# SAGE self products issued between the adjacency products of the first quarter

## The diff under test

Inside the first quarter's loop over the tiles, `between(t)` is called ahead of each tile's two adjacency products. From tile 4 on, group `j` has its transposes issued ahead of tile 4 + 3j and its weight products ahead of tile 6 + 3j, for seven groups, up to tile 24. Buffers, banks, waits and VectorE's program stay as they were; the wait for the weights of layer 1 (`w1_ready`) now stands ahead of tile 4, and a group's weight products come ahead of the transposes of the next group.

```diff
-            def spmm(i, q, gi, hview, midway=None):
+            def spmm(i, q, gi, hview, midway=None, between=None):
...
                     if t == 10 and midway is not None:
                         midway()
+                    if between is not None:
+                        between(t)
                     for c in range(2):
                         ins = mm(ps[0:m1 - m0, bank + c, 0:hw], hview[:, t, :, :, :].rearrange("p g h f -> p (g h f)")[:, m0:m1],
                                  adj[:, t, QCOL[q] + c * hw:QCOL[q] + (c + 1) * hw], start=(t == 0), stop=(t == NT - 1))
...
-            def node_conv(i, wv, meanwhile=None):
+            def node_conv(i, wv, between=None):
                 for q in range(4):
-                    spmm(i, q, 0, H1, (lambda: node_tiles(i, q - 1, wv)) if q else None)
-                    if q == 0 and meanwhile is not None:
-                        meanwhile()
+                    spmm(i, q, 0, H1, (lambda: node_tiles(i, q - 1, wv)) if q else None, between if q == 0 else None)
                 node_tiles(i, 3, wv)
...
-            def self_product(layer, wv):
-
-                if layer == 0:
-                    pe.wait_ge(s["w1_ready"], 5)
-                idf = wreg[:, 288:416]
-
-                def transposes(j):
-                    k = 7 * layer + j
+            def self_product(layer, t):
+
+                wv = wreg[0:C, 3 * C * layer:3 * C * layer + C]
+                j, part = (t - 4) // 3, (t - 4) % 3
+                k = 7 * layer + j
+                if part == 0 and 0 <= j < 7:
+                    if k == 0:
+                        pe.wait_ge(s["w1_ready"], 5)
                     if k >= 2:
                         pe.wait_ge(s["self_evac"], k - 1)
-                    for t in range(4 * j, min(4 * j + 4, NT)):
-                        ins = nc.tensor.transpose(ps[0:C, 4 + k % 2, P * (t % 4):P * (t % 4) + P], hA[:, t, :], idf)
+                    for x in range(4 * j, min(4 * j + 4, NT)):
+                        ins = nc.tensor.transpose(ps[0:C, 4 + k % 2, P * (x % 4):P * (x % 4) + P], hA[:, x, :], wreg[:, 288:416])
                     ins.then_inc(s["tr_done"], 1)
-
-                transposes(0)
-                for j in range(7):
-                    k = 7 * layer + j
-                    if j < 6:
-                        transposes(j + 1)
+                if part == 2 and 0 <= j < 7:
                     pe.wait_ge(s["tr_evac"], k + 1)
-                    for t in range(min(4, NT - 4 * j)):
-                        ins = mm(ps[:, 6 + k % 2, C * t:C * t + C], turned(k)[:, t * P:t * P + P], wv, start=True, stop=True)
+                    for x in range(min(4, NT - 4 * j)):
+                        ins = mm(ps[:, 6 + k % 2, C * x:C * x + C], turned(k)[:, x * P:x * P + P], wv, start=True, stop=True)
                     ins.then_inc(s["self_done"], 1)

             pe.wait_ge(s["adj_noi"], 1)
-            node_conv(4, wreg[0:C2P, C:2 * C], lambda: self_product(0, wreg[0:C, 0:C]))
-            node_conv(5, wreg[0:C2P, 4 * C:5 * C], lambda: self_product(1, wreg[0:C, 3 * C:4 * C]))
+            node_conv(4, wreg[0:C2P, C:2 * C], lambda t: self_product(0, t))
+            node_conv(5, wreg[0:C2P, 4 * C:5 * C], lambda t: self_product(1, t))
```

## What the kernel has to compute

```python
def _sage_mean(x, src, dst, W_self, W_neigh, b, n_nodes):
    deg = segment_sum(ones, dst)
    agg = segment_sum(x[src], dst)
    h_neigh = agg / jnp.maximum(deg, 1.0)[:, None]
    return x @ W_self + h_neigh @ W_neigh + b

h = relu(_sage_mean(features, src, dst, W_self1, W_neigh1, b1, n))
out = _sage_mean(h, src, dst, W_self2, W_neigh2, b2, n)
```

## Baseline

| what | value |
|---|---|
| time, median of 3 runs | 1745.39 us (1742.39 to 1746.34) |
| the profiled execution's own time | 1752.3 us |
| its span in the profile | 1750.5 us |
| TensorE matmul busy (PE) | 1456.3 us, 83% of the span |
| VectorE busy (DVE) | 1108.5 us, 63% |
| ScalarE busy (ACT) | 574.6 us, 33% |
| GpSimd busy (POOL) | 937.1 us, 54% |
| mean granted TensorE clock | 0.914 of full |
| layer 1: first adjacency product, first transpose, second quarter's first product | 883.63, 894.25, 913.16 us |
| layer 2: the same | 949.40, 959.57, 978.84 us |
| evacuating copy of four transposes, VectorE L988, median | 0.67 us |
| adjacency products of the first layer: the second quarter's first 20; the 50 from 919.10 us on | 4.83 us, 8.29 us |

### Its profile

One profiled execution on the slowest core, in us unless ns is written; L12 is line 12 of the kernel. 1 busy time (PEld: TensorE's weight loads), 2 busy tenths in 40 slices (PEclk: granted clock), 3 DMA queues, 4 the chain that ended last, 5 costly groups with the idle time before them and its releaser, 6 DMA issues.

```text
span 1750.5 us, 30063 instructions
## 1 busy us (share of the span) xinstructions
PE 1456.3 (83%) x8781; PEld 924.3 (53%) x8781; DVE 1108.5 (63%) x3298; ACT 574.6 (33%) x956; POOL 937.1 (54%) x1273
## 2 busy tenths in 40 slices
PE   5999999977899679969778979946988888888874
PEld 3555555456445275547656767633554444444443
DVE  5999999843534525652332372446988888787876
ACT  1444444321211101101001063214655555555551
POOL 0322222477777777767770000047777777777770
PEclk9999999978899889967669788977999999999997
DMA  4211111210111250111000000036333333333340
GB/s 107 63 59 58 58 58 58 63 12 2 35 42 42 71 135 21 31 46 23 2 3 2 1 1 22 1 75 84 94 90 88 87 89 87 88 86 89 86 102 14
DMA packets 127184, 95.12 MB, mean 54 GB/s; under 512 B 54454, under 2 KB 112851, under 8 KB 126995
## 3 DMA queue, kind: packets, MB, share of 16 engines
q1 hardware_dynamic: 97858, 69.58, 14.2%
q0 software_dynamic: 27648, 24.55, 7.4%
q10 hardware_dynamic: 1608, 0.06, 0.1%
HBM read 72.98 MB, written 21.13 MB: 54 GB/s over the span
## 4 chain that ended last, share of the span: by engine, by line
PE 46%; POOL 21%; DVE 13%; issue 10%; DMA 4%; ACT 3%; POOLq 2%; DVEq 0%; ACTq 0%; SPq 0%
POOL adj L578 20%; PE ps L1501 18%; PE ps L1553 6%; DVE H L677 5%; PE ps L1396 3%; PE ps L1699 2%; PE ps L1595 2%; PE ps L1679 2%; PE ps L1527 2%; PE ps L1402 2%; PE ps L1609 2%; PE ps L1425 2%; POOLq L522 2%; DVE H L678 1%; ACT adj L1312 1%
## 5 line engine op out<-in xcount | busy, mean ns | idle before, releaser
L1699 PE MATMUL ps<-adj 128*128 128x392 f16 x2496 | 438.1, 333 | 82.5 <-DVE adj L1101 82.5
L555 POOL DMA_INDIRECT zst<-in_node_type,zix x416 | 415.2, 998 | 156.8 <-issue 131.1
L578 POOL DMA_INDIRECT adj<-hv_nodes,H x416 | 407.1, 979 | 131.7 <-issue 125.6
L1699 PEld LDWEIGHTS ps<-adj 128*128 128x128 f16 x2496 | 238.0, 99 | 254.2 <-DVE adj L1101 83.8
L1501 PE MATMUL ps<-adj,H 128*96 128x384 f16 (+3 forms) x1800 | 323.7, 343 | 48.7 <-ACT H L1249 48.7
L1501 PEld LDWEIGHTS ps<-adj,H 128*96 128x96 f16 (+1 forms) x1800 | 207.8, 117 | 158.8 <-issue 59.3
L677 DVE TENSOR_SCALAR H<-dinv_q,big 128x400 f16<-128x400 f16 x784 | 199.6, 314 | 28.2 <-PE ps L1396 27.8
L1396 PE MATMUL ps<-H 128*128 128x400 f16 x784 | 163.0, 340 | 21.5 <-DVE H L678 20.4
L524 POOL COPY big<-big 128x12 f32 x196 | 31.2, 197 | 224.5 <-DVE H L678 179.7
L1396 PEld LDWEIGHTS ps<-H 128*128 128x128 f16 x784 | 81.3, 117 | 106.3 <-issue 60.6
L1192 ACT ACTIVATE adj<-ps 128x400 f32 (+1 forms) x196 | 98.7, 504 | 114.0 <-PE ps L1396 110.3
(11 more groups left out here) (305 smaller groups left out, 1964.2 us busy)
## 6 DMA issues: line engine op xcount, KB each, us to landing
adj<-type_src_rows SPq DMA_DIRECT2D x104, 119.0 KB
adj<-gate_edges SPq DMA_DIRECT2D x104, 96.0 KB
S<-in_edge_attr SPq DMA_DIRECT2D x104, 80.0 KB
zst<-in_node_type,zix POOLq DMA_INDIRECT x416
adj<-hv_nodes,H POOLq DMA_INDIRECT x416
S<-relu SPq DMA_DIRECT2D x24, 216.0 KB
gate_edges<-big SPq DMA_DIRECT2D x26, 192.0 KB
gate_edges<-S SPq DMA_DIRECT2D x26, 192.0 KB, 2.0
```

Source lines behind the costliest of these rows:

```text
L555: g.indirect_dma_start(out=zst[:, j % 2, k:k + 1], out_offset=None, in_=d["node_type"][:, None], in_offset=bass.IndirectOffsetOnAxis(ap=zi ...
L578: g.indirect_dma_start(out=lh[:, b % LB, k, :], out_offset=None, in_=HV_d, in_offset=bass.IndirectOffsetOnAxis(ap=ldst[:, c:c + 1], axis=0 ...
L1699: ins = mm(ps[:, 2 * g_ + c, 0:SH], mst[:, par, k, 2 * FW * g_:2 * FW * (g_ + 1), :].rearrange("p m a -> p (m a)"), ohn[:, par, k, c * SH: ...
```

## Timing with the edit

New time over old: 0.9892, so faster.

The changed kernel takes 1725.62 us (median of 4 runs, 1723.05 to 1727.60) against 1744.64 us before (4 runs). The ratio is 0.9892, with a 95% interval of 0.9876 to 0.9908: 19.0 us faster. The profiled execution took 1723.05 us with a span of 1721.3 us, against 1752.3 us with a span of 1750.5 us for the one of before. The two spans lie 29 us apart, more than the medians. So what follows is read from stretches.

The account below looks back on a forecast made before the run. TensorE's queue was taken to bound the changed part. Saving 6.5 us in the quarter and some 2.2 us of recovery in each layer, 17.4 us in all, gave 1728 us, range 1723 to 1749 us.

Parts of the forecast that it names:

- a doubt: In the mixed quarter, whether TensorE holds the full clock: narrow 48-column f32 stays at 0.50; expected to hold through wide f16 products.
- The first quarter with the self products: Each layer's first quarter plus self products on TensorE: forecast to take 23.0 us against 29.5 us, saving 6.5 us a layer.
- The unit costs: In the mixed quarter at full clock: 0.62 us for four transposes and 1.09 us for four weight products.
- the allowance of 4.0 us a layer: Added to the mixed quarter's work: about 2.5 us for starting cold and some 1.5 us for leftover stays and slower clock rise.
- the cold start: Start of each layer's first quarter at the low clock, as before the change: about 2.5 us.
- the forecast's own sum of the parts at the full clock: Mixed quarter's work: transposes 3.9 us, weight products 6.8 us, adjacency products 8.3 us; 19.0 us together.
- Stays: TensorE's waits for VectorE, 0.45 us or so a group: 0.66 us of adjacency products beside a 0.7 us copy hides nearly all.
- The recovery: Start of the second quarter, adjacency products slowed by the low clock: some 2.2 us saved in each layer.
- The path: From first-quarter adjacency products to the second quarter, waits run through TensorE, so all 17.4 us saved lie on the chain.
- The other side: Clock never rises in the mixed quarter: 34.6 us against 29.5 us, twice, so 1755 us; chance of slower 0.14.
- A late rise: Clock rises late in the mixed quarter, ending between the forecast and the slower case, near 1740 us; no separate chance given.

## Review

### Why the prediction was right

- **The main cause.** The gain comes from TensorE's clock. Take in each of the two layers the stretch from its first adjacency product to the weight products in its second quarter. The same instructions kept TensorE busy for 62.68 us in these two before and for 48.35 us after, 14.3 us of the 19.8 us saved, while the mean granted clock rose from 0.68 and 0.65 to 0.92 and 0.89. The other 5.4 us are stays for VectorE that are now covered by adjacency products (6.90 to 1.46 us). The kernel gained 19.0 us.
- **What lowers the clock, forecast only as a doubt, and decided by runs.** The prediction counted on the wide f16 adjacency products to hold the full clock within the mixture. With the self products (transposes and weight products, f32) left in one go but VectorE's order changed so that TensorE hardly waits, the clock still fell to 0.50 (1.2 GHz) in the middle of unbroken work, and the kernel took 1736.7 us against 1746.1 us. With the work mixed but stays of 0.78 us put into every group, it held 1.00 (2.4 GHz) for 15 and 20 us at a stretch, apart from one fall at the last group of the first layer, and TensorE was busy for 48.87 us in the two stretches, nearly the 48.35 us of the change. So it is the narrow f32 work in one piece that brings the clock down, not the stays. The Trainium skill, "TensorE: Matmul & The Clock Gate", section "A second HAM failure mode: psum-queue depth-cycling", ascribes an oscillating clock to short idle times between groups of matmuls. By that rule the run with a stay in every group should have lost its clock again and again, and here the measurement decides against it: one fall in two layers.
- **Transposes or weight products.** Part 4 of the same page of the Trainium skill, "PE-mode transpose", says that transposes do not count as busy for the clock in the same way. That would fit the fall, but transposes are not needed for narrow work to run at the low clock: an earlier stage of the kernel before has only 48-column f32 weight products, 100 of them in 23.2 us, and the clock stayed at 0.50 although TensorE was busy for 5.00 of 5.00 us in the window shown, while wide adjacency products brought it up within 3.3 to 5.6 us. In that stage the clock was low from the start, so it shows that such products do not raise the clock, not that they alone would lower it. Transposes were not tried without weight products. Nor do the runs here part the width of the narrow products from their f32 type, but 144-column f32 products held 1.00 with TensorE busy for 4.40 of 5.00 us. The rows of before, the timeline and then a window in it:

```profile
777.57 23.20 PE L1595 MATMUL ps<-wreg,S 72*128 72x48 f32 x100 [0.68 <-DVE wreg L930]
...
785.00:790.00 5.00, 5.00 (x23) 4.88 (x23) 1.18 (x6) 0.00 (x0) 3.78 (x5) 0.50 0.33 84
```

- **The first quarter with the self products, forecast at 23.0 us against 29.5 us.** Up to the second quarter's first product (897.2 and 954.0 us) it took 21.3 us in the first layer and 22.0 us in the second, so the saving forecast at 6.5 us a layer was 8.2 and 7.5 us. The unit costs held: 1.09 us for a group's weight products, 0.60 us for its transposes against 0.62. What was mis-sized is the allowance of 4.0 us a layer for the cold start (2.5 us) and for left stays and a later rise of the clock (1.5 us). By the forecast's own sum of the parts at the full clock, 19.0 us, only 2.3 and 3.0 us of it were used. The stays came to 0.75 and 0.71 us. The clock was up 3.8 us behind the start in the first layer and 5.7 us in the second, of which about half, by estimate 1.9 and 2.9 us, is lost. That these and the stays add up to 0.4 and 0.6 us more than was used lies within what such sums can tell, since the lengths of neighbouring rows overlap a little.
- **Stays.** Four adjacency products, 0.66 us, were to stand between a group's transposes and its weight products, beside a copy of 0.7 us, so that nearly all of the waiting would go. It did: about 0.13 us a group is left, and once in each layer 0.22 us.
- **The recovery, forecast at 2.2 us a layer.** This is what the second quarter's first 20 adjacency products lose while the clock is still low behind the self products. From the first of them to the weight products it was 4.67 and 5.94 us before, and 3.3 us in both layers after: 1.4 and 2.6 us saved.
- **The path.** The whole saving was expected to reach the end. The runs agree: 19.8 us in the stretches, 19.0 us in the medians, and with the second layer alone changed its stretch fell by 10.1 us and the kernel by 10.9 us.
- **The other side, 1755 us** with the clock never rising in the mixed quarter, did not occur in any run. A late rise was the milder case, near 1740 us. Behind a layer's first product the clock rose after 3.2 to 5.7 us where narrow work stood among the first products, and after 3.3 to 5.6 us where all of them were wide, so no delay by the mixture is shown. In the two profiles the first layer's rise came 1.3 us earlier than before and the second's some 1.5 us later, which is spread in both directions and nearly cancels.

The forecast was 17.4 us less than before, 1728 us, with a range of 1723 to 1749 us. The stretches saved 19.8 us, 2.4 us more: the quarter was forecast 1.7 us too long in the first layer and 1.0 us in the second, and the recovery 0.4 us too large in the two together. The measured 1725.6 us lie 2.4 us below the forecast, but that the two figures are the same is chance, as the medians show 19.0 us and the kernel before came out 0.8 us lower than the 1745.4 us that the forecast started from.

### What to carry to other kernels

Look at the granted clock beside the busy share: a run of small f32 matmuls can be fully busy and yet run at half the rate (0.50 in this kernel), and it makes the wide products behind it slow as well (20 of them took 4.83 and 6.11 us before, where the full rate gives 3.3 us). Move such work in small groups between wide products that do not depend on it, and place enough products between a step and the wait for its copy. In this kernel that was worth 10 us for each 25 transposes and 25 weight products. Removing the waits alone gave 7.8 of the 19.8 us in the stretches, and mixing with the waits left in gave 10.6 us.

### What the runs showed of the hardware that was not expected

- The clock fell with TensorE wholly busy (100% between 889 and 902 us in the run with stays removed), and held with it busy for 78% (11.69 of 15.00 us) when the wide products were spread through the work.
- Even when a mixed quarter starts at the low clock, it rises: 3.8 and 5.7 us behind the first product with the change, while eight adjacency products and then the first transposes, and in the second layer the first weight products too, were issued. In the kernel before, with only wide products, the rise came 5.1 and 4.2 us behind the first, and with the stays removed 3.4 and 5.6 us.
- The same instructions ahead of it had the first SAGE layer start at 875.9 to 884.1 us in six profiled executions. Such a spread is nearly as large as one layer's gain, so stretches or repeated times have to be compared and not single spans.
